# Graph attention plus mixture of experts: one 64 x 64 attention product per sequence in place of one 128 x 128 block-diagonal product per pair

**Profiler page.** One profiled execution on the slowest core, in us unless ns is written; L12 is line 12 of the kernel. 1 busy time (PEld: TensorE's weight loads), 2 busy tenths in 40 slices (PEclk: granted clock), 3 DMA queues, 4 the chain that ended last, 5 costly groups with the idle time before them and its releaser, 6 DMA issues.

```text
span 938.5 us, 23625 instructions
## 1 busy us (share of the span) xinstructions
PE 833.0 (89%) x6634; PEld 720.4 (77%) x6635; DVE 628.9 (67%) x1794; ACT 385.5 (41%) x743; POOL 499.8 (53%) x483
## 2 busy tenths in 40 slices
PE   6887888778886089999999999999999999999993
PEld 4565676566665079988999899999899999899982
DVE  3698889898887644666656666656666556666552
ACT  2465646545644033343333333333333333333330
POOL 3123577587687763555445545445545445545454
PEclk9898978987785589999999999999999999999997
DMA  6153654654554552333333333333323333323210
GB/s 179 15 163 100 187 186 146 198 187 145 183 162 150 190 158 74 110 98 94 87 92 93 97 90 86 94 96 106 96 73 97 97 98 101 96 60 96 87 36 2
DMA packets 77724, 105.73 MB, mean 113 GB/s; under 512 B 20206, under 2 KB 60142, under 8 KB 77682
## 3 DMA queue, kind: packets, MB, share of 16 engines
q1 hardware_dynamic: 57330, 53.56, 21.6%
q0 software_dynamic: 19776, 50.63, 15.7%
q10 hardware_dynamic: 576, 1.07, 0.3%
HBM read 62.43 MB, written 46.45 MB: 116 GB/s over the span
## 4 chain that ended last, share of the span: by engine, by line
PE 65%; DVE 15%; DMA 11%; issue 5%; POOL 2%; ACT 1%; SPq 1%; DVEq 0%; POOLq 0%; ACTq 0%
PE bank L1356 13%; PE bank L1357 13%; PE bank L1358 13%; PE bank L1383 6%; PE bank L1384 6%; PE bank L1385 6%; PE bank L1344 3%; DMA wst<-in_L_ffn_W_dram 3%; DMA wtops<-wtop 3%; DVE wmax L979 2%; DVE wall L1000 2%; DMA wtop<-wmax 2%; POOL disp L547 2%; PE bank L1262 1%; DVE uu L881 1%
## 5 line engine op out<-in xcount | busy, mean ns | idle before, releaser
L1356 PE MATMUL bank<-rows,wall 128*128 128x256 f16 x1136 | 310.4, 273 | 0.0
L1357 PE MATMUL bank<-rows,wall 128*128 128x256 f16 x1136 | 310.3, 273 | 0.0
L1358 PE MATMUL bank<-rows,wall 128*128 128x256 f16 x1136 | 310.2, 273 | 0.0
L600 POOL DMA_INDIRECT out_dram<-xs,yidx x142 | 144.2, 1015 | 221.3 <-DVE xs L1152 199.3
L593 POOL DMA_INDIRECT xs<-out_dram,yidx x142 | 149.8, 1055 | 73.0 <-issue 41.9
L732 ACT ACTIVATE exh<-xs 128x512 f16<-128x512 f32 x142 | 89.4, 630 | 213.4 <-DVE xs L1137 213.4
L547 POOL DMA_INDIRECT disp<-rows,idx x128 | 134.3, 1049 | 46.4 <-issue 44.6
L1384 PE MATMUL bank<-wall,exh 128*128 x568 | 154.9, 273 | 0.0
L1383 PE MATMUL bank<-wall,exh 128*128 x568 | 154.9, 273 | 0.0
L1385 PE MATMUL bank<-wall,uu 128*128 x568 | 154.8, 273 | 0.0
L1137 DVE SCALAR_TENSOR_TENSOR xs<-bank,tsc,xs 128x512 f32<-128x512 f32 x142 | 106.4, 749 | 43.4 <-ACT xs L726 24.4
(11 more groups left out here) (179 smaller groups left out, 1186.6 us busy)
## 6 DMA issues: line engine op xcount, KB each, us to landing
wst<-in_L_ffn_W_dram SPq DMA_DIRECT2D x24, 512.0 KB
x1s<-disp SPq DMA_DIRECT2D x36, 260.0 KB
whs<-disp SPq DMA_DIRECT2D x35, 260.0 KB, 3.0
xs<-in_x_dram SPq DMA_DIRECT2D x16, 512.0 KB, 5.2
out_dram<-x1s SPq DMA_DIRECT2D x16, 512.0 KB, 4.9
xs<-out_dram,yidx POOLq DMA_INDIRECT x142, 2.8
out_dram<-xs,yidx POOLq DMA_INDIRECT x142
adjs<-in_adj_dram SPq DMA_DIRECT2D x16, 128.0 KB, 4.5
```

Of the source, the lines that this page charges most:

```text
L600: v.indirect_dma_start(out_rows, bass.IndirectOffsetOnAxis(ap=yidx[t % 4][:, j:j + 1], axis=0), yr[t % 2][:, j, :], None, bounds_check=T - ...
L1356: v.matmul(dst, hi, xhi[s][:, k, :], start=(k == 0), stop=False)
L1357: v.matmul(dst, hi, xlo[s][:, k, :], start=False, stop=False)
L1358: last = v.matmul(dst, lo, xhi[s][:, k, :], start=False, stop=(k == KD - 1))
```

**Old kernel.**

| what | value |
|---|---|
| median of 3 runs (lowest to highest) | 942.95 us (942.39 to 945.62) |
| the profiled execution's own time | 940.41 us |
| its span | 938.5 us |
| 130 to 210 us: VectorE / TensorE busy | 70.49 / 65.60 us of 80 |
| 210 to 290 us: VectorE / TensorE busy | 67.77 / 63.89 us of 80 |
| granted TensorE clock in these two | 0.86 / 0.78 |
| 390 to 938 us: TensorE / VectorE busy | 533.40 / 330.98 us of 548 |

**Reference program.**

```python
# x: (128, 64, 256), adj: (128, 64, 64)
Wh = jnp.einsum('bsi,io->bso', layernorm(x), W)
e = leaky_relu(Wh @ a[:256] + swapaxes(Wh @ a[256:], 1, 2))
attention = softmax(where(adj > 0.5, e, -9e15), axis=1)
x = x + elu(jnp.einsum('bst,bto->bso', attention, Wh))
# then a mixture of 8 experts (top 2, hidden size 512) on layernorm(x)
x = x + moe(layernorm(x))
```

**Change tried.** The zero-filled block-diagonal tile of probabilities becomes a dense one of 128 partitions by four tiles by 64 columns, written by one VectorE operation per group. Each tile's attention product becomes two matmuls: partitions 0 to 63 into output partitions 0 to 63, and partitions 64 to 127 into 64 to 127. The two clearing operations at the start go, and the counts of the semaphore that they raised are lowered from 13 to 11.

```diff
-        pblk = [sb(f"pblk{i}", [P, G, P]) for i in range(2)]
+        prob = [sb(f"prob{i}", [P, G, S]) for i in range(2)]
...
-            v.memset(pblk[0][:], 0.0).then_inc(dve_set, 1)
-            v.memset(pblk[1][:], 0.0).then_inc(dve_set, 1)
...
             def attention(g):
                 c3.settle()
                 after(dve, att_done, G * (g.number - 1))
-                for b in range(2):
-                    h = slice(b * S, (b + 1) * S)
-                    v.tensor_tensor(pblk[g.slot2][h, :, h], pex[h, :, :],
-                                    ainv[h, :].unsqueeze(2).to_broadcast([S, G, S]), ALU.mult).then_inc(pblk_ready, 1)
+                v.tensor_tensor(prob[g.slot2][:], pex[:], ainv[:].unsqueeze(2).to_broadcast([P, G, S]), ALU.mult)\
+                    .then_inc(prob_ready, 1)
                 c3.end()
...
                 if j == 0:
-                    pe.wait_ge(pblk_ready, 2 * (g.number + 1))
-                v.matmul(ps_h[j // H][:, (j % H) * D:(j % H + 1) * D], pblk[g.slot2][:, j, :], whs[g.slot2][:, j, 0:D],
-                         start=False, stop=True, skip_group_check=True).then_inc(att_done, 1)
+                    wait_apart(pe, prob_ready, g.number + 1)
+                for b in range(2):
+                    h = slice(b * S, (b + 1) * S)
+                    last = v.matmul(ps_h[j // H][h, (j % H) * D:(j % H + 1) * D], prob[g.slot2][h, j, :],
+                                    whs[g.slot2][h, j, 0:D], start=False, stop=True, skip_group_check=True)
+                last.then_inc(att_done, 1)
```

More of the change, by code:

```diff
@@ L297, in gat_moe_kernel @@
         aexp_ready = sem("aexp_ready")
-        pblk_ready = sem("pblk_ready")
+        prob_ready = sem("prob_ready")
         att_done = sem("att_done")
@@ L618, in _ @@
             v = nc.scalar
-            act.wait_ge(dve_set, 13)
+            act.wait_ge(dve_set, 11)
             for k in range(KD):
@@ L795, in _ @@
             dve.wait_ge(pool_set, 12)
-            dve.wait_ge(dve_set, 13)
+            dve.wait_ge(dve_set, 11)
             dve.wait_ge(bgb_ready, 1)
@@ L1197, in _ @@
             pe.wait_ge(small_loaded, 64)
-            pe.wait_ge(dve_set, 13)
+            pe.wait_ge(dve_set, 11)
             v.matmul(banks[6][:, 0:NE], ones1[:], bg_sb[:], start=True, stop=True).then_inc(bg_done, 1)
```

**Forecast.** VectorE, busiest in the attention stage (roughly the first 300 us), was taken to wait in the weights' loop in nearly every pair; of 7.0 us saved about 1.8 us stayed, discounted to 1 us, giving 942 us, range 936 to 950.

**Effect.** Run time went up by 0.66%.

The changed kernel took 949.05 us (median of six runs, 945.39 to 954.55) against 944.13 us for the kernel before on the same chip (six runs, 942.39 to 946.22). The ratio is 1.0066, 95% interval 1.0037 to 1.0095: slower by about 0.7% (the two medians alone are 0.5% apart). The profiled execution took 945.39 us, the fastest of the six, with a span of 943.5 us against 938.5.

A forecast was written before the change was run, and what follows sets the result against it.

The forecast's parts named there:

- no change as the likeliest case: Whole kernel: the time stays the same, chance 0.43, against 0.30 for faster and 0.27 for slower.
- the sum: Attention stage: 7.0 us less VectorE work, about 1.8 us kept in pairs without a wait, discounted to 1 us.
- 0.44 us of VectorE per group: Probability write in attention: two half-height products take 0.86 us, one full-height operation 0.42 us, so 0.44 us less per group.
- TensorE's products: Attention products on TensorE: eight in place of four; if the two quarters run beside each other, the 1.13 us stays.
- the saving would be swallowed by waits: VectorE in attention reaches its wtops or wst wait earlier and waits longer; only two of eight pairs keep the gain.
- 7.0 us were forecast for the writes: Probability writes in attention: 16 x 0.44 = 7.0 us of VectorE, 0.7% of the time, if all of it counted.
- The strongest way to the slower side: Attention products: quarters run one after the other, some 1.5 us per pair pass the waits, seven times; about 953 us.
- 2.1 us more per group: TensorE in attention: a group's four products take about 2.1 us more if the quarters run one after the other.

**Why the prediction was wrong.**

**The outcome.** A gain of about 1 us was forecast (942 us), with no change as the likeliest case; the kernel became 0.66% slower, 949.05 us against 944.13. The main cause is the length of VectorE's program, not what the change does in a group. With two clearing operations fewer at the start, or one write fewer per group, VectorE stands still where the first stage's hardware loop jumps back for its second pass, and more packets pass on an instruction queue there. In the changed kernel that is 1.24 and 0.85 us of waits for issue, with four packets on the instruction queue q14 between 180 and 202 us in place of one, and six in place of one up to 265 us. The kernel before, with only its two clearing operations moved from VectorE to GpSimd, took 946.97 us against 941.77, ratio 1.0051 (1.0031 to 1.0072), and VectorE stood still for 3.66 us at that place. The whole change, with VectorE's program filled up to its old number of instructions, had one packet, no such wait and a ratio of 1.0020 (0.9997 to 1.0043).

**The step that failed** is the sum. It counted two things, 0.44 us of VectorE per group and TensorE's products, discounted the gain to 1 us and put everything else at nothing, without a reason. The removed instructions also moved everything behind them in VectorE's instruction stream. With only the two clearing operations moved to GpSimd, the term that was left out measured 0.5% of the time, 4.8 us by the ratio (941.77 x 0.0051); the stand-still in that kernel's trace was 3.66 us. The forecast could have had such a term: the change takes instructions out of a program with a hardware loop.

The Trainium skill, page "Runtime: NRT & Kernel Launch", section "Instruction fetch mechanics", says that each engine's sequencer fetches its instructions ahead through a DMA queue of its own, in sequence, and that a branch to a page outside the current window makes the engine wait for a fetch. The trace agrees as to the stand-still where the loop jumps back (1.24 us in the changed kernel, none in the one before); that the target lay outside the window in the one and not in the other is not shown. That section gives 16 KiB as the block of a refill; the four packets on q14 are 0.03 MB together, so a packet there is some 8 KB, and whether two make a block is not shown.

**That the saving would be swallowed by waits** was right. The saving itself was sized right: 7.0 us were forecast for the writes, and VectorE's busy time fell by 7.5 us with the two clearing operations in it. With the stand-still taken out by filler instructions, VectorE was busy 7.4 us less and waited 7.9 us more for the weights and their maxima (23.9 us in place of 16.0, 60 to 300 us). In the changed kernel these waits were 28.7 us. VectorE is the busiest engine of the stage, yet less work on it only lengthened its waits. The loop of the weights (load, maxima through DRAM, split) as what sets the period fits this; no run changed that loop by itself.

**The strongest way to the slower side**, the quarters running one after the other, named the right side for the wrong reason. For two tiles the eight quarter records took 1.08 us and the four full ones before 1.13 us. (The forecast's 2.1 us more per group, had they not, is two times 1.13, so rather 2.3; nothing hangs on it.) The Trainium skill, page "TensorEngine Tiling (Array Packing)", section "Key Properties", says that different tiles can load weights and multiply in parallel; the trace agrees with these two numbers. With the quarters in, two half-height writes and VectorE's program at its old length the ratio was 1.0028 (1.0006 to 1.0050), so they may cost up to half a per cent and at least very little; how much isn't settled.

**A theory that fell.** Shorter VectorE work lets the load of a later group's x start some 0.6 to 0.8 us sooner after the last weight split (5.0 us after its start in place of 5.8, in the pair around 200 us), while the weights are still landing. Holding the x load until they had landed brought nothing: the changed kernel took 1.0101 of the time before, and the maxima still came 8.0 to 9.6 us after that split.

**What stays open.** Why the first length meets one packet at the jump back and the shorter ones four wasn't tried beyond these lengths (1794 executed VectorE instructions with one packet; 1792, 1778 and 1776 with four or five). That the four packets are VectorE's is read from their time and from VectorE being the engine that stands; the queue's rows don't name an engine. How the 4.8 us divide between the stand-still and what it shifts in later transfers is not separated either. Against the kernel before, the eleventh group's scores came 1.50 us later in the changed kernel's trace and the last group's 6.22 us; with the clearing operations on GpSimd it was 5.70 and 11.76 us. But in the whole change at the old length, without a stand-still, the last group's scores were 4.05 us later too, and its traced execution took 944.49 us against the changed kernel's 945.39. So single traces do not divide the loss; the cause rests on the ratios. Of these 1.0066 (1.0037 to 1.0095) and 1.0020 (0.9997 to 1.0043) for the whole change still overlap slightly. The kernel with only the clearing operations moved stands clear of 1 by itself.

**What to carry to other kernels.**

Before a saving is put into a sum, look at what its engine waits for next: VectorE's 7 us went into two DMA waits that stood directly behind the work that was shortened. In a kernel with hardware loops, a change of a few instructions can make an engine stand still where the loop jumps back; look for waits for issue there and compare the packets on the instruction queues before a loss of half a per cent is blamed on the arithmetic. A control that keeps the program's length with filler instructions separates the two.

**What the runs showed of the hardware.**

- Two 64 x 64 quarters on opposite corners of the array, fp32, ran in the time of one full product: 1.08 us for the four quarters of two tiles in eight records, against 1.13 us for two tiles in four records.
- A VectorE product over 64 partitions by 256 elements takes as long as one over 128 partitions: two took 0.86 us, one full-height one 0.42 us.
- Two instructions fewer at the start of VectorE's program went with 3.66 us of standing still at the loop's jump back, 190 us later, and cost 0.5% of the whole time.
- Between 180 and 265 us, about the loop's second pass, the instruction queue q14 carried one packet in the kernel before and six in the changed one.
